# One marks instruction for four tiles, a ring of twelve mark tiles, and TensorE's loop written per third of the ring, in the weighted sums of a graph network

## What was changed

The marks get twelve buffers instead of four. One DVE `tensor_tensor` with two broadcast operands makes the marks of all four tiles at the start of a turn, once the weights are there and PE has done with the turn three before; its semaphore goes up by four at once. DVE's messages stay one instruction per tile. PE's loop is written out for three turns per pass, since the place of the marks in the ring depends on the turn: three turns ahead of the loop, five passes of three turns, and three turns behind it, where it was one turn ahead, nineteen passes of one turn, and one sum behind. `e.oh` moves into the buffers of the edge stages.

```diff
--- before.py
+++ after.py
@@ -986,12 +986,12 @@
         def _(v):
             def turn(it, r, big):
 
-                hold(v, (wts, it + 1), *([(got[r], big * 16 + 16)] if table is None else []))
+                hold(v, (wts, it + 1), (used, (it - RT + 1) * U), *([(got[r], big * 16 + 16)] if table is None else []))
+                v.tensor_tensor(e.oh[:, r * U:(r + 1) * U, :], e.lane[:, None, :].to_broadcast([P, U, P]),
+                                e.dloc[:, bass.ds(it * U, U), None].to_broadcast([P, U, P]), ALU.is_equal).then_inc(oh, U)
                 for u in range(U):
 
                     hold(v, *([got.of_tile(r * U + u, big)] if table is not None else []), (used, it * U + (u + 1 - U)))
-                    v.tensor_scalar(e.oh[:, u, :], e.lane[:, :], e.dloc[:, bass.ds(it * U + u, 1)], None,
-                                    ALU.is_equal).then_inc(oh, 1)
                     v.tensor_tensor(e.gb2[:, u, :].rearrange("p (h d) -> p h d", h=H),
                                     e.gb0[:, r * U + u, :].rearrange("p (h d) -> p h d", h=H),
                                     e.wt[:, bass.ds(it * U + u, 1), 0:H].rearrange("p a h -> p h a").to_broadcast([P, H, DH]),
@@ -1009,21 +1009,27 @@
                     i = pe.transpose(e.ps[7][:, u * H:(u + 1) * H], e.rowb[0:H, u * P:(u + 1) * P], e.ident[0:H, 0:H])
                 i.then_inc(turned, 1)
 
-            def sums(it):
+            def sums(it, r):
                 for u, blk in enumerate(node_blocks(e, it * U, U)):
                     hold(pe, (oh, it * U + (u + 1)), (msg, it * U + (u + 1)))
-                    pe.matmul(e.ps[6][:, bass.ds(blk * 16, H)], e.oh[:, u, :],
+                    pe.matmul(e.ps[6][:, bass.ds(blk * 16, H)], e.oh[:, r * U + u, :],
                               e.wt[:, bass.ds(it * U + u, 1), 0:H].rearrange("p a h -> p (a h)"), start=False, stop=True,
                               skip_group_check=True)
-                    pe.matmul(e.acc[:, bass.ds(blk * D, D)], e.oh[:, u, :], e.gb2[:, u, :], start=False, stop=True,
+                    pe.matmul(e.acc[:, bass.ds(blk * D, D)], e.oh[:, r * U + u, :], e.gb2[:, u, :], start=False, stop=True,
                               skip_group_check=True).then_inc(used, 1)
 
-            def turn(it):
-                weights(it + 1)
-                sums(it)
             weights(0)
-            turns(pe, NI - 1, turn)
-            sums(NI - 1)
+            for r in range(RT):
+                weights(r + 1)
+                sums(r, r)
+            with pe.Fori(1, NI // RT - 1) as big:
+                for r in range(RT):
+                    weights(big * RT + (r + 1))
+                    sums(big * RT + r, r)
+            for it in range(NI - RT, NI):
+                if it + 1 < NI:
+                    weights(it + 1)
+                sums(it, it % RT)
 
 def divide_sums(e, name, H, guard, bias=None):
 
@@ -1794,7 +1800,6 @@
         e.some = sb("some", [P, NB])
         e.idx = sb("idx", [P, 3, 2, IS], I32)
         e.lg = sb("lg", [P, U, 16])
-        e.oh = sb("oh", [P, U, P])
         e.rowb = sb("rowb", [16, U * P])
         e.edge0 = sb("edge0", [P, 16])
         e.ends = sb("ends", [P, 16])
@@ -2168,6 +2173,7 @@
     e.gb0 = sb("gb0", [P, RING, D], F32, scope)
     e.gb2 = sb("gb2", [P, U, D], F32, scope)
     e.wt = sb("wt", [P, NT, 16], F32, scope)
+    e.oh = sb("oh", [P, RING, P], F32, scope)
     e.segA = sb("segA", [P, 16 * SEG], F32, scope)
     e.segF = sb("segF", [P, 16 * SEG], F32, scope)
     e.segB = sb("segB", [P, 16 * SEG], F32, scope)
```

## The program it belongs to

```python
# first layer (8 heads); the third has 16 heads and the fourth 8, with the same form
e = jnp.exp(a - mx[dst])
s = jax.ops.segment_sum(e, dst, num_segments=N)
msg = v[src] * (e / s[dst])[:, :, None]          # one row of 512 floats per edge
agg = jax.ops.segment_sum(msg, dst, num_segments=N).reshape(N, D)
```

## The kernel as it stood

| | |
|---|---|
| time, median of 3 runs | 2634.63 us (2633.57 to 2638.52) |
| span of the profiled execution | 2631.8 us |
| PE busy | 1987.8 us (76%) |
| DVE busy | 1423.0 us (54%) |
| ScalarE (ACT) busy | 831.4 us (32%) |
| GpSimd (POOL) busy | 882.6 us (34%) |
| PE, sums of messages (L1018) | 504 instructions, 286.3 us, mean 659 ns |
| DVE, messages (L995) | 252 instructions, 172.6 us, mean 685 ns |
| DVE, marks (L993) | 252 instructions, 74.8 us, mean 297 ns |
| GpSimd, indirect DMA of one tile (L720) | 168 instructions, 159.8 us, mean 951 ns |

### One profiled run, no edit

One profiled execution on the slowest core, in us unless ns is written; L12 is line 12 of the kernel. 1 busy time (PEld: TensorE's weight loads), 2 busy tenths in 40 slices (PEclk: granted clock), 3 DMA queues, 4 the chain that ended last, 5 costly groups with the idle time before them and its releaser, 6 DMA issues. The chain is left out here.

```text
span 2631.8 us, 39619 instructions
## 1 busy us (share of the span) xinstructions
PE 1987.8 (76%) x7874; PEld 1191.0 (45%) x7875; DVE 1423.0 (54%) x3379; ACT 831.4 (32%) x2050; POOL 882.6 (34%) x989
## 2 busy tenths in 40 slices
PE   5570089596698798976579999999996697634683
PEld 2220033253354443443258888888885353322341
DVE  5764477364200466851267777777775473310554
ACT  0210034200210102641167777777774002101000
POOL 0287065174000465620043333333330000066571
PEclk9795599798799899988789999999998798855796
DMA  1110365265200475633144444444441650010462
GB/s 51 58 40 7 104 190 172 70 181 159 114 0 3 146 207 154 197 77 128 61 140 139 140 142 137 138 142 142 142 141 52 225 187 0 32 25 6 126 173 72
DMA packets 137100, 290.92 MB, mean 111 GB/s; under 512 B 43594, under 2 KB 51376, under 8 KB 136397
## 3 DMA queue, kind: packets, MB, share of 16 engines
q0 software_dynamic: 60352, 183.84, 24.9%
q1 hardware_dynamic: 73644, 102.70, 12.0%
q10 hardware_dynamic: 3040, 3.65, 0.5%
HBM read 249.82 MB, written 40.20 MB: 110 GB/s over the span
## 5 line engine op out<-in xcount | busy, mean ns | idle before, releaser
L1018 PE MATMUL psum<-gb,oh 128*128 128x512 f32 x504 | 286.3, 659 | 0.0
L713 POOL COPY idx<-srcI 128x6 int32 (+1 forms) x84 | 20.8, 248 | 756.0 <-POOLq L221 319.2
L1541 ACT ACTIVATE units<-psum,bkvc,gkvc 128x128 f32<-128x128 f32 x672 | 239.6, 445 | 0.8 <-PE psum L1495 0.8
L1428 POOL DMA_INDIRECT qg<-d_tq,idx x84 | 79.3, 945 | 347.9 <-DVE lg L1601 346.6
L720 POOL DMA_INDIRECT gb<-d_ts,idx x168 | 159.8, 951 | 66.8 <-issue 40.2
L995 DVE TENSOR_TENSOR gb<-gb,wt 128x512 f32<-128x512 f32 x252 | 172.6, 685 | 0.1
L1297 PE MATMUL psum<-msgs,marks 128*128 128x512 f32 x336 | 167.7, 623 | 5.1 <-DVE msgs L1258 4.1
L993 DVE TENSOR_SCALAR oh<-lane,dloc 128x128 f32<-128x128 f32 x252 | 74.8, 297 | 175.8 <-PE psum L1018 71.5
L1015 PEld LDWEIGHTS psum<-wt,oh 128*128 128x128 f32 x504 | 93.3, 197 | 135.2 <-issue 133.9
L1533 ACT ACTIVATE hid<-hid,nb,rs 128x512 f32<-128x512 f32 x168 | 128.0, 809 | 53.1 <-DVE nb L1580 53.1
L1214 ACT ACTIVATE msgs<-t,srt 128x128 f32<-128x128 f32 x252 | 78.2, 388 | 200.1 <-DVE t L1242 192.7
(11 more groups left out here) (323 smaller groups left out, 4372.5 us busy)
## 6 DMA issues: line engine op xcount, KB each, us to landing
d_vd<-vout SPq DMA_DIRECT2D x84, 256.0 KB, 2.5
gb<-d_vd SPq DMA_DIRECT2D x21, 1024.0 KB, 5.5
W<-in_L_gnn_W SPq DMA_DIRECT2D x2, 4096.0 KB, 19.9
spread<-d_dlocd SPq DMA_DIRECT2D x6, 896.0 KB, 4.2
h3r<-d_h3d SPq DMA_DIRECT2D x84, 64.0 KB, 3.3
Wqkv<-in_L_gnn_Wqkv SPq DMA_DIRECT2D x1, 3072.0 KB
d_h3d<-h SPq DMA_DIRECT2D x21, 128.0 KB
gb<-d_ts,idx POOLq DMA_INDIRECT x168, 4.0
```

The source lines that it names most:

```text
L1018: pe.matmul(e.acc[:, bass.ds(blk * D, D)], e.oh[:, u, :], e.gb2[:, u, :], start=False, stop=True, skip_group_check=True).then_inc(used, 1)
L1541: i = a.activation(e.units[:, (4 * k + c) * P:(4 * k + c + 1) * P], e.ps[3 + k][:, c * P:(c + 1) * P], ACT.Relu, scale=e.gkvc[:, 4 * k + c ...
```

## Expected

The prediction took PE to bound the third layer's sums and gathers the first and fourth. Gains of 0.6 us (earlier last messages) and about 3 us (less gather stretch) made about 3.5 us: forecast 2631 us, range 2617 to 2645.

## On the chip

The edit cost 0.56% of the run time.

The changed kernel takes 2649.16 us (2648.37 to 2651.88, 4 runs) against 2634.10 us of the kernel before beside it (2633.18 to 2638.52): ratio 1.0056, 95% interval 1.0042 to 1.0070. It is slower by 15 us, outside the range that was given. The profiled execution has a span of 2647.3 us, 15.5 us more than before. DVE does what it was to do: 3190 instructions for 3379, 1414.3 us busy for 1423.0.

A forecast was written before the change was run, and what follows sets the result against it.

The forecast's parts named there:

- a quarter of the gathers' stretch comes back, 3 us: Fourth layer: less DVE busy time and marks away from landings return a quarter of 11 us stretch, about 3 us.
- The 0.6 us for earlier last messages: First and fourth layer: no marks between landing and message, so each stage's last message comes about 0.3 us earlier.
- The case named on the other side: Gathers starting under 0.68 us messages stretch 0.07 us more, 12 us over 168, ending near 2646 us; slower: chance 0.20.
- 0 us, since TensorE is saturated: Third layer's sums: DVE waits for PE, so its saving of some 0.5 us a turn is idle time; 0 us.
- DVE's saved instructions: All three layers: DVE's saving from merged marks falls in idle time; third layer, some 0.5 us a turn.
- TensorE's loop end: Third layer's sums: PE's loop end is hidden behind its matmuls, so writing it out removes nothing, 0 us.

## Afterwards

### Why the prediction was wrong

**The main cause.** The marks were moved off the place just ahead of each message. In the first and fourth layer's sums GpSimd's gathers set the pace, and a gather that starts just behind the start of a DVE `tensor_tensor`, as the messages are, is held up until about 0.1 us before that instruction's end. Before, a landing started a short mark of about 0.29 us and then the message, and a gather that began just after a landing fell under the mark, which held it by only 0.02 us on average (28 gathers of the two layers); it was already under way when the message started. So in these rows of the kernel before (timeline, fourth layer: start us, us, engine, line, operation):

```profile
2552.01 0.29 DVE L993 TENSOR_SCALAR oh<-lane,dloc 128x128 f32<-128x128 f32 x1 [1.67 <-DMA gb<-d_th,idx]
2552.11 1.00 POOL L720 DMA_INDIRECT gb<-d_th,idx  x1 [0.30 <-issue]
2552.21 0.68 DVE L995 TENSOR_TENSOR gb<-gb,wt 128x512 f32<-128x512 f32 x1
```

After, the landing starts the 0.69 us message at once, and a gather that follows 0.08 us behind it takes 1.44 us instead of 0.94 us. Gathers held by 0.1 us or more rose from 20 to 31 of 84 in the first layer and from 30 to 46 in the fourth; the gathers took 124.8 and 128.9 us before and 128.4 and 133.1 us after. The time that gathers were held under messages rose from 16.8 to 20.2 us in the two layers, and under marks, now one instruction of 0.69 us per turn, from 0.6 to 3.6 us. One execution differs from another: with the marks ahead of each message the fourth layer's gathers took 125.4 us in one kernel and 128.9 us in another. But the six kernels without that all lie above both in each layer, at 128.4 to 133.8 us in the first and 131.1 to 134.1 us in the fourth. With the marks put back ahead of each message, and TensorE's loop and the ring left as changed, the kernel took 2637.95 us beside 2636.83 us, a ratio of 1.0003 (0.9989 to 1.0017): within that interval the whole loss hangs on the marks' place and form on DVE.

**The step that failed: a quarter of the gathers' stretch comes back, 3 us.** The prediction had the right pair, DVE's instructions and the gathers, and the wrong sign. It reckoned with DVE's busy time, which did fall, and with marks away from landings. But the marks beside the landing were the harmless ones: they kept the message away from the start of the next gather. With the marks of all turns but the first three left out, the kernel with less DVE work still took 2644.92 us, 1.0030 (1.0014 to 1.0046) of the time before, and its gathers 130.2 and 131.1 us; they were held 22.9 us under messages alone. Cutting the one instruction into four short ones at the same place gave back nothing that is clear of the noise (2647.47 us, 1.0038, 1.0022 to 1.0054, gathers 133.8 and 132.9 us).

**The 0.6 us for earlier last messages** does not stand out either: from the end of the last gather to the last matmul the fourth layer took 5.83 us before, 5.49 us in the changed kernel, and 6.09 to 6.38 us in the five others without the marks ahead of each message.

**The case named on the other side** was this one: messages that start at once on a landing stretch the next gather, with 12 us for 168 gathers and an end near 2646 us. The mechanism was right, and the prediction gave a slower kernel a chance of 0.20. In the two profiles, of which the changed one is 15.5 us longer, the gathers took 7.9 us more, and the two layers' sums 10.5 us more. That its 2646 us came so near the measured 2649.16 us is in part luck: a gather took some 0.04 us more on average and not 0.07 us, and 2.9 us in the third layer, which it did not count, help to make that up. In the first layer 2.9 us of the 10.5 us come after the last gather, in 9.3 us where the trace has a mean granted clock of 0.63 of full speed (part of it at the lower level, 1.2 GHz, after TensorE had waited 1.33 and 0.55 us), against 1.00 in the 6.4 us before the change; in five other executions without the marks ahead of each message this stretch took 5.8 to 6.6 us, so most of those 2.9 us belong to that one execution.

The Trainium skill, page SBUF — State Buffer, section "Who interferes with whom", says that a DVE instruction with two inputs in SBUF contends with a GpSimd instruction that reads SBUF, and that the order of issue decides which of them waits. The changed kernel's trace agrees: a gather that started 0.13 us behind a message of two SBUF inputs took 1.40 us, one under no DVE instruction 0.94 us, and 38 gathers that started under no DVE instruction and were under way when a message or a marks instruction started took 0.97 us at most.

**The step that failed in the third layer: 0 us, since TensorE is saturated.** TensorE's saturation hung on a small transfer that the prediction didn't look at. Messages without a mark ahead of them end about 0.2 us earlier, so SyncE's 1 MB load is issued 0.15 us behind ScalarE's 32 KB row load and not 0.33 us. (The row load brings the next turn's weights; the 1 MB load brings rows for a later one.) The row load then takes 1.9 us on average instead of 1.4 us, TensorE's sequencer waits for it and reads late which blocks of nodes the turn's tiles belong to, and TensorE idles 4.0 us instead of 0.5 us; the sums take 123.5 us and not 120.6 us. With the 1 MB load issued 0.70 us behind the row load they took 119.8 us, and with the two issued together 143.9 us (one run of each; in the second TensorE idled 14.0 us and then ran for 20 us at the lower clock level, 1.2 GHz).

**What held.** No run shows a gain from DVE's saved instructions, in any of the three layers, and TensorE's loop end cost nothing that could be seen: with the loop written out and the marks as before, the third layer's sums took 120.5 us against 120.6 us. About 2 us of the 15.5 us lie in stages whose code is unchanged; no run here tells what they are, and the kernel before itself ranged from 2629.63 to 2646.18 us in 22 runs.

### What to carry to other kernels

An engine with idle time still sets when others may start: before merging or moving its instructions, look at which transfer or gather starts just after each of them, and what it would start under instead. A short instruction between a landing and a long one can be worth its time as a spacer. Where a saturated engine depends on a small load each turn, see how far ahead of the next big load it is issued, for 0.2 us can be the whole margin.

### What the runs showed of the hardware that was not expected

A gather on GpSimd is held until about 0.1 us before the end of the DVE `tensor_tensor` it starts under: 1.40 us for one that started 0.56 us ahead of that end, 0.94 us undisturbed. One that started under no DVE instruction and is under way when the `tensor_tensor` starts is not held (38 in the changed kernel, 0.97 us at most). Four messages in a row held a gather to the end of the last of them: in the kernel with four short marks at the head of the turn, two gathers took 3.45 and 2.68 us. The first of them had started 0.13 us ahead of the first message, under a short mark, so a mark ahead does not always shield a gather. A 32 KB load on a DMA queue of its own, from its issue to its last packet, took 1.4 us when a 1 MB load followed 0.33 us or more behind it, 1.7 to 1.9 us at 0.12 to 0.15 us, and 3.1 us when both were issued together (means of 17 turns). The releaser that a profile names for a wait can be wrong when the engine's own sequencer is late: a wait of 1.60 us was put down to the marks of the next turn, while the marks needed had been made 5 us earlier.
